# First chunk's B ahead of its C, and another order of SyncE's transfers, in a Mamba block with a routed FFN

### What does this kernel compute?

```python
def layernorm(x, eps=1e-5): ...                      # over the 128 features

def mamba(x, ...):                                   # per sequence of 1024 tokens, DI=256, DS=16, DR=64
    h = layernorm(x) * norm_w + norm_b
    xi, z = split(h @ in_proj_w.T)
    u = silu(causal_conv4(xi) + conv_b)
    dt, B, C = split(u @ x_proj_w.T, [64, 80])       # 64 | 16 | 16
    dt = softplus(dt @ dt_proj_w.T + dt_proj_b)
    A = -exp(A_log)
    # for every token t, channel d, state n:
    #   h[d,n] = exp(dt[d]*A[d,n]) * h[d,n] + dt[d]*u[d]*B[n];   y[d] = sum_n h[d,n]*C[n]
    y = scan(dt, u, B, C) + u * D
    return (y * silu(z)) @ out_proj_w.T + x

def ffn(x, ...):                                     # 9 paths of width 32, one chosen per token
    xm = mix of each token with its two neighbours
    paths = (xm @ W1 + b1) @ W2 + b2
    best = argmax(tanh(xm @ Wo1 + bo1) @ Wo2 + bo2)
    return layernorm(x + paths[best]) * gamma + beta

x = layernorm(x + mamba(x));  x = layernorm(x + ffn(x))
```

### What does the change do?

The first chunk's B and C came in one replication of four transfers with one semaphore. Now B is replicated right after its store, on a semaphore of its own, and C follows after the stores of dt and dt*u of the second block. The second chunk's B and C are replicated right after their store, ahead of that chunk's dt and dt*u. The late weights, one transfer of 800 KB behind chunk 0's rows, become two: the output projection's (wo) behind the second chunk's B and C, the rest behind the second chunk's rows. In chunks 1 to 4, dt*u of the second block is stored after the first block has been replicated, and no longer ahead of it. On TensorE, project_b(0) stands ahead of the sum of unit 0 and no longer behind it.

```diff
--- before.py
+++ after.py
@@ -258,6 +258,7 @@
         wz_loaded = sem("wz_loaded")
         convr_loaded = sem("convr_loaded")
         mid_loaded = sem("mid_loaded")
+        wo_loaded = sem("wo_loaded")
         tail_loaded = sem("tail_loaded")
         pads_ready = sem("pads_ready")
         warm_ready = sem("warm_ready")
@@ -278,6 +279,7 @@
         bc_stored = sem("bc_stored")
         dt_stored = [sem(f"dt_stored{k}") for k in range(BLK)]
         du_stored = [sem(f"du_stored{k}") for k in range(BLK)]
+        first_b_loaded = sem("first_b_loaded")
         bc_loaded = [sem(f"bc_loaded{c}") for c in range(NC)]
         dt_loaded = [[sem(f"dt_loaded{c}_{k}") for k in range(BLK)] for c in range(NC)]
         du_loaded = [[sem(f"du_loaded{c}_{k}") for k in range(BLK)] for c in range(NC)]
@@ -411,21 +413,33 @@
                 sp.dma_start(bc_dram[c].rearrange("n (w t) -> (n w) t", w=2 * NG),
                              xd[DR:DR + 2 * DS, c % 2, 0:CH[c]]).then_inc(bc_stored, 16)
 
+            def spread_bc(c, cols, loaded):
+                for n in range(NP):
+                    sp.dma_start(bc_rep[DW * n:DW * (n + 1), c % 2, cols],
+                                 bc_dram[c][n:n + 1, cols].broadcast_to([DW, cols.stop - cols.start])
+                                 ).then_inc(loaded, 16)
+
             def replicate_bc(c):
                 sp.wait_ge(bc_stored, 16 * (c + 1))
                 if c >= 2:
                     sp.wait_ge(pool_prod, pool_made(W * (c - 1) - 1))
                     sp.wait_ge(cmul_done, W * (c - 1))
-                cols = slice(0 if c == 0 else len(DVE_N) * CH[c], 2 * NG * CH[c])
-                for n in range(NP):
-                    sp.dma_start(bc_rep[DW * n:DW * (n + 1), c % 2, cols],
-                                 bc_dram[c][n:n + 1, cols].broadcast_to([DW, cols.stop - cols.start])
-                                 ).then_inc(bc_loaded[c], 16)
-
-            def store_rows(c, k):
+                spread_bc(c, slice(len(DVE_N) * CH[c], 2 * NG * CH[c]), bc_loaded[c])
+
+            def replicate_first_b():
+                sp.wait_ge(bc_stored, 16)
+                spread_bc(0, slice(0, NG * CH[0]), first_b_loaded)
+
+            def replicate_first_c():
+                spread_bc(0, slice(NG * CH[0], 2 * NG * CH[0]), bc_loaded[0])
+
+            def store_dt(c, k):
                 cols = slice(k * CH[c], (k + 1) * CH[c])
                 sp.wait_ge(*dt_made(c, k))
                 sp.dma_start(dt_dram[c][k].rearrange("d (j t) -> (d j) t", j=J), dtv[:, cols]).then_inc(dt_stored[k], 16)
+
+            def store_du(c, k):
+                cols = slice(k * CH[c], (k + 1) * CH[c])
                 sp.wait_ge(du_ready, du_count(c, k))
                 sp.dma_start(du_dram[c][k].rearrange("d (j t) -> (d j) t", j=J), duv[:, cols]).then_inc(du_stored[k], 16)
 
@@ -458,18 +472,26 @@
                         store(c)
                     if q == before(c, "PROJ_DBL"):
                         store_bc(c)
-                        if c != 1:
+                        if c == 0:
+                            replicate_first_b()
+                        else:
                             replicate_bc(c)
+                        if c == 1:
+                            sp.dma_start(tail[:, 0:BLK * DM], tail_in[:, 0:BLK * DM]).then_inc(wo_loaded, 16)
                     if q == before(c, "POOL_SOFT"):
-                        for k in range(1 if c == 0 else 0, BLK):
-                            store_rows(c, k)
-                        for k in range(BLK):
-                            if (c, k) != (0, 0):
-                                replicate_rows(c, k)
-                            if (c, k) == (1, 0):
-                                replicate_bc(c)
+                        if c > 0:
+                            store_dt(c, 0)
+                            store_du(c, 0)
+                        store_dt(c, 1)
                         if c == 0:
-                            sp.dma_start(tail[:, :], tail_in).then_inc(tail_loaded, 16)
+                            store_du(c, 1)
+                            replicate_first_c()
+                        else:
+                            replicate_rows(c, 0)
+                            store_du(c, 1)
+                        replicate_rows(c, 1)
+                        if c == 1:
+                            sp.dma_start(tail[:, BLK * DM:], tail_in[:, BLK * DM:]).then_inc(tail_loaded, 16)
             sp.wait_ge(bc_stored, 16 * NC)
             for k in range(BLK):
                 sp.wait_ge(dt_stored[k], 16 * (NC - 1 + k))
@@ -601,7 +623,7 @@
 
                 if 0 in ks:
                     if c == 0:
-                        pe.wait_ge(tail_loaded, 16)
+                        pe.wait_ge(wo_loaded, 16)
                     take("out", c)
                     pe.wait_ge(x_loaded[0 if c == 0 else 1 if c == 1 else 2], 16)
                 cols = bank_of("out", c)[:, :].rearrange("p (i m) -> p i m", m=DM)
@@ -636,6 +658,8 @@
 
             def hidden_block(dst, c, cols):
 
+                if c == FFNS[0]:
+                    pe.wait_ge(tail_loaded, 16)
                 if c < NC - 1:
                     pe.wait_ge(*freed("mix", c))
                     return mm(dst, w1[:, cols], mixed_of(c), start=True, stop=True)
@@ -751,6 +775,8 @@
             project_z(0)
             for q in range(2 * STEPS):
                 s, odd = q // 2, q % 2
+                if q == FIRST_B:
+                    project_b(0)
                 if not odd and 0 <= s - SUM_LAG < UNITS:
                     sum_states(s - SUM_LAG)
                 for c in range(1, NC):
@@ -786,8 +812,6 @@
                 for c in range(1, NC):
                     if q == before(c, "PROJ_DBL"):
                         project_dbl(c)
-                if q == FIRST_B:
-                    project_b(0)
                 for c in range(2, NC):
                     if q == before(c, "PROJ_XA"):
                         project_xa(c)
@@ -1045,7 +1069,7 @@
                 c, k, n = unit(s)
                 first = min(i for i in range(NG) if i not in DVE_N)
                 if n == first:
-                    pool.wait_ge(bc_loaded[c], 16 * NP)
+                    pool.wait_ge(*((first_b_loaded, 16 * NP) if c == 0 else (bc_loaded[c], 16 * NP)))
                     pool.wait_ge(du_loaded[c][k], 16 * NP)
                 if s >= ST_RING * NG:
                     pool.wait_ge(cmul_done, s - ST_RING * NG + 1)
@@ -1183,7 +1207,7 @@
                 if s == 0:
                     dve.wait_ge(pads_ready, 1)
                     dve.wait_ge(rep_full, 2)
-                    dve.wait_ge(bc_loaded[0], 16 * NP)
+                    dve.wait_ge(first_b_loaded, 16 * NP)
                 if s < NG:
                     tt(segments(s)[:, :, 1:], first_rep(by_bank),
                        bc_of(0)[:, 0, n, :].unsqueeze(1).broadcast_to([P, J, CH[0]]), ALU.mult).then_inc(dve_prod, 1)
```

### Where does the old version spend its time?

The page is one execution under the profiler, slowest core; times in us unless marked ns, Lnnn a source line. Parts: engine busy times, 40 slices in busy tenths (PEclk is TensorE's granted clock), DMA queues, the critical chain, the costliest instruction groups (busy, mean ns, idle before and its releaser), DMA issues.

```text
span 182.6 us, 2608 instructions; the slowest of 8 cores (178.5 to 182.6 us)
## 1 busy us (share of the span) xinstructions
PE 141.2 (77%) x774; PEld 87.5 (48%) x774; DVE 133.0 (73%) x237; ACT 131.9 (72%) x297; POOL 124.1 (68%) x101
## 2 busy tenths in 40 slices
PE   6899978999562799593797558996797968679760
PEld 2337954567260356271445323662543754448640
DVE  5086298785549999659997746999998499663443
ACT  3434799985997768996679799467977196935942
POOL 0309434696879799999999999979979477400000
PEclk9999995559968559968589785799758796966785
DMA  5700759598877960096970004473000000000010
GB/s 46 232 1 4 175 93 230 136 197 209 200 166 197 231 137 0 7 155 154 230 185 2 0 5 101 80 130 56 0 0 4 0 16 13 0 5 28 15 31 14
DMA packets 10000, 15.91 MB, mean 87 GB/s; under 512 B 2561, under 2 KB 7297, under 8 KB 9986
## 3 DMA queue, kind: packets, MB, share of 16 engines
q1 hardware_dynamic: 9986, 15.75, 39.1%
HBM read 13.15 MB, written 2.59 MB: 86 GB/s over the span
## 4 chain that ended last, share of the span: by engine, by line
PE 23%; ACT 22%; DVE 18%; issue 15%; POOL 14%; DMA 6%; SPq 1%; DVEq 0%; POOLq 0%; ACTq 0%
DVE st L1216 9%; ACT dec L889 8%; POOL yc L1074 7%; POOL st L1053 5%; PE bank L614 3%; ACT L959 3%; DMA head<-in_head 3%; PE bank L641 2%; DMA bc_rep<-bc_rows 2%; DVE st L1199 2%; PE bank L633 2%; PE bank L610 2%; PE dec L646 2%; POOL duv L1085 1%; ACT L972 1%
## 5 line engine op out<-in xcount | busy, mean ns | idle before, releaser
L1216 DVE TENSOR_TENSOR_SCAN st<-dec,st 128x996 f32<-128x996 f32 (+2 forms) x40 | 73.8, 1858 | 13.8 <-ACT dec L889 13.6
L1074 POOL TENSOR_TENSOR yc<-st,bc_rep 128x992 f32<-128x992 f32 (+2 forms) x39 | 70.0, 1805 | 16.0 <-DVE st L1216 16.0
L889 ACT ACTIVATE dec<-dt_rep,head 128x248 f32<-128x248 f32 (+2 forms) x156 | 59.1, 421 | 7.6 <-DVE st L1216 7.4
L1053 POOL TENSOR_TENSOR st<-du_rep,bc_rep 128x992 f32<-128x992 f32 (+2 forms) x18 | 35.6, 1980 | 0.0
L596 PE MATMUL by_bank<-yc,mid 128*32 128x248 f32 (+2 forms) x320 | 26.2, 415 | 1.5 <-POOL yc L1074 1.5
L1199 DVE TENSOR_TENSOR st<-du_rep,by_bank 128x992 f32<-128x992 f32 (+2 forms) x18 | 18.1, 1005 | 3.8 <-DMA du_rep<-du_rows 2.1
L502 PE MATMUL bank<-ht,wcx 128*128 128x248 f32 (+1 forms) x64 | 15.2, 396 | 0.0
L898 ACT ACTIVATE rs<-mv,eps 128x2 f32<-128x2 f32 (+2 forms) x14 | 4.1, 292 | 14.7 <-DVE mv L1237 9.5
L596 PEld LDWEIGHTS by_bank<-yc,mid 128*32 128x32 f32 x320 | 7.8, 121 | 13.5 <-issue 7.8
L502 PEld LDWEIGHTS bank<-ht,wcx 128*128 128x128 f32 x64 | 12.5, 219 | 3.1 <-issue 1.6
L641 PE MATMUL bank<-xm,tail 128*128 128x256 f32 (+3 forms) x18 | 7.5, 534 | 3.7 <-ACT u L825 3.1
(11 more groups left out here) (168 smaller groups left out, 241.5 us busy)
## 6 DMA issues: line engine op xcount, KB each, us to landing
dt_rep<-dt_rows SPq DMA_DIRECT2D x24, 124.0 KB, 3.5
du_rep<-du_rows SPq DMA_DIRECT2D x24, 124.0 KB, 3.9
bc_rep<-bc_rows SPq DMA_DIRECT2D x12, 186.0 KB, 4.4
tail<-in_tail SPq DMA_DIRECT2D x1, 800.0 KB, 6.7
dt_rows<-dtv SPq DMA_DIRECT2D x6, 124.0 KB, 2.6
du_rows<-duv SPq DMA_DIRECT2D x6, 124.0 KB, 2.1
bc_rep<-bc_rows SPq DMA_DIRECT2D x4, 156.0 KB, 3.5
dt_rep<-dt_rows SPq DMA_DIRECT2D x8, 62.0 KB, 2.8
```

Of the source, the lines that this page charges most:

```text
L889: last = activate(cols[:, j, 1:], times[:, j, :], ACT.Exp, scale=a_cols[:, J * k + j, n:n + 1])
L1053: tt(segments(s)[:, :, 1:], replicas(du_rep, c)[:, :, k, :], bc_of(c)[:, 0, n, :].unsqueeze(1).broadcast_to([P, J, CH[c]]), ALU.mult).then ...
L1074: tt(products_of(s), segments(s)[:, :, 1:], bc_of(c)[:, 1, n, :].unsqueeze(1).broadcast_to([P, J, CH[c]]), ALU.mult).then_inc(cmul_done, 1)
L1216: nc.vector.tensor_tensor_scan(states, dec[s % 2][:, 0:size], states, 0.0, ALU.mult, ALU.add).then_inc(scan_done, 1)
```

### How long did it take before?

| | |
|---|---|
| median of 3 runs | 187.3 us (187.02 to 187.77) |
| profiled execution, its own time | 184.41 us |
| its span on the slowest core (core 2) | 182.6 us |
| spans of the eight cores | 178.5 to 182.6 us |
| busy on core 2 | PE 141.2, DVE 133.0, ACT 131.9, POOL 124.1 us |
| granted TensorE clock, 22 to 36 us and 36 to 52 us | 0.71 and 0.82 |
| GpSimd (POOL) busy, 66 to 110 us | 44.0 of 44 us |
| DMA engines busy, 36 to 66 us | 0.87 to 0.88 |

### What happened to the run time?

Slower: a run takes 1.2% more time than it did.

The median of 20 runs is 187.02 us, against 186.85 us for the kernel before in 20 runs; the means are 186.92 +- 0.22 and 186.29 +- 0.33 us. The ratio is 1.0121, with a 95% interval of 1.007 to 1.0172: the change makes the kernel slower, by 1.2% by this ratio and by 0.3% by the means. The forecast was 186.1 us and a gain of 0.6%.

A forecast was written before the change was run, and what follows sets the result against it. The prediction took the kernel to be bound, where the change acts, by the start of its scan, with VectorE idle 3.52 us until B and C land. Sum: 187.3 - 1.2 = 186.1 us, range 184.4 to 187.7 us.

The forecast's parts named there:

- the wait for chunk 1's dt*u: VectorE's wait of 2.09 us at chunk 1, claimed to lie under the ScalarE chain ahead of that chunk's decays.
- the way to the other side: Chunk 1's B and C ahead of its dt and dt*u: 2.09 us wait grows by 3 us; 188.4 us; slower 0.12.
- the gain at the front: First chunk's start on VectorE: with B landing earlier, the first product moves from 22.43 to about 21.2 us, gaining 1.2 us.
- the replication of dt*u on TensorE: Ahead of the first product: claimed to end last, at 21.08 us, after B lands at 20.5 to 21 us.
- a gapless TensorE: TensorE nearly gapless from 30.05 us to chunk 2's convolution, leaving about 1.0 us of gain at chunk 1's first scan.
- The weights leaving the way: Late weights no longer ahead of chunk 1's dt*u, though B and C come ahead of it; no size given.

### Why was the prediction wrong?

**The main cause is the place of the second chunk's B and C, which the prediction saw but priced at nothing.** The prediction said that the wait for chunk 1's dt*u lay under ScalarE's longer chain, and named its growth only as the way to the other side, at 12%. With B and C of chunk 1 put back behind the first block's rows, and everything else of the change kept, the mean span of the cores falls from 182.09 +- 0.15 to 181.30 +- 0.14 us, which is the kernel before (181.49 +- 0.09 us) within the error. Done alone in the kernel before, the same move makes the mean span 2.26 us longer and the time 2.2% longer; part of that comes from the late weights, which there stand right in front. So the rival that the prediction named is what happened, at another size: the wait for dt*u grew by 1.4 us as the mean of the cores (1.8 to 3.1 us), not by 3 us, and the rival's 188.4 us has no sum behind it (187.3 us plus 3 us less a slack of 1.97 us is 188.3 us, and the gain at the front isn't taken off).

The mechanism is a queue. SyncE stores dt, waits for the store, and then issues four replications. The store is 124 KB, but behind 744 KB of B and C it lands late: on one core (core 7) it took 5.6 us to land, against 3.6 us before and 1.9 us with B and C put back, and its replication went out at 37.83 us instead of 34.85 us, from a store issued at 32.2 us both times. With the change SyncE waited 1.4 to 4.2 us for this store on all eight cores, with B and C put back on none. As the mean of the cores the replication went out at 36.52 us instead of 33.78 us, and VectorE's product that needs dt*u started at 43.59 us instead of 41.33 us. The Trainium skill, page "DMA: Bandwidth & Descriptors", section "Queues, rings and completion order", says that on each DMA engine the descriptors of one queue are consumed in ring order; by that rule a small store waits for the large transfers issued before it, and the trace agrees in that its landing took 5.6 us behind them and 1.9 us ahead of them.

**The slack was read from one core, the wrong one.** On core 2, the only one the prediction looked at, chunk 1's first scan came 1.97 us behind the end of VectorE's own work (46.96 and 48.93 us), since the convolution of chunk 2 had taken 4.71 us there:

```profile
45.80 1.16 DVE L1199 TENSOR_TENSOR st<-du_rep,by_bank 128x992 f32<-128x992 f32 x1
48.93 2.23 DVE L1216 TENSOR_TENSOR_SCAN st<-dec,st 128x996 f32<-128x996 f32 x1 [1.96 <-ACT dec L889]
```

On core 7 the convolution took 3.62 us and the slack was 0.36 us, and on five of the eight cores it was under 0.5 us:

```profile
47.09 2.23 DVE L1216 TENSOR_TENSOR_SCAN st<-dec,st 128x996 f32<-128x996 f32 x1 [0.36 <-ACT dec L889]
```

From the product that waits for dt*u to that scan VectorE has three instructions back to back, so the scan moved with dt*u on such cores. After the change three cores of the eight started that product later than 44.5 us, where none had before.

**The gain at the front was nearly right, its way to the end was not.** B alone landed earlier: the first product moved from 22.34 to 21.38 us as the mean of the cores, 0.96 us, where 1.2 us was forecast, and the fifth by 1.87 us. B still landed last on seven of eight cores, where the forecast had the replication of dt*u on TensorE end last. The second step that failed is that a gapless TensorE would carry about 1.0 us of this to chunk 1. The fourth scan, which follows the fifth product, started only 0.40 us earlier: it waits for its decays from ScalarE. TensorE in turn wasn't gapless: before the convolution of chunk 2 it waited 0.39 to 2.92 us for a product of VectorE on six of eight cores, against two of eight before. At the seventh scan (the ninth is chunk 1's first) 0.46 us was left in the profiled execution of the change. Over the three profiled kernels without the early B the seventh scan starts at 39.24 us on average, and over the five with it at 39.01 us: 0.2 us. Between stands the chain of chunk 1's own projections (convolution, activation, projection, dt, softplus), which starts at 20.3 us as the mean of the cores (20.4 us after) from inputs that B has nothing to do with, and ScalarE's own work in its fixed order. Before, ScalarE waited for a scan of VectorE there on all eight cores, 0.35 to 1.98 us. After, three cores still did, two waited for this chain (0.26 and 0.30 us) and three waited for nothing. So ScalarE could start the softplus of chunk 1 only 0.40 us earlier as the mean of the cores. Core 7, ScalarE ahead of that softplus, before (the decays wait 1.21 us for a scan) and then after (the table load waits for the dt projection on TensorE):

```profile
29.51 0.71 ACT L889 ACTIVATE dec<-dt_rep,head 128x156 f32<-128x156 f32 x2 [1.21 <-DVE st L1216]
```

```profile
29.44 1.28 ACT L882 ACT_TABLE_LOAD   x1 [0.26 <-PE bank L580]
```

With the early B and the early project_b(0) alone in the kernel before, the first product started 0.97 us earlier and the mean span was 181.54 +- 0.23 us against 181.49 +- 0.09 us: nothing that can be told from the error reaches the end, and what was left at the seventh scan, 0.2 us, would be within it. In the profiled executions the convolution of chunk 2 started 0.58 us earlier after the change but took 4.61 us instead of 3.90 us as the mean of the cores, and ended at 42.19 us against 42.07 us. That this convolution, at the lower clock on more cores, takes the gain back over all runs is not shown: with half of that convolution left out in both kernels, the early B was still worth nothing (180.87 +- 0.16 against 180.70 +- 0.11 us).

**The weights leaving the way was a gain that the prediction left out of the sum.** With them put back, the changed kernel's mean span was 0.86 us longer. In the kernel before they stood ahead of chunk 1's store of B and C, but nobody waited there for that store; once B and C are to be replicated early, SyncE itself waits for it: 3.8 to 4.9 us on the eight cores when only this was changed in the kernel before, 1.2 to 1.7 us with the change.

**What stays open:** the later store of the second block's dt*u in chunks 1 to 4 was not tried by itself. The changed kernel with chunk 1's B and C put back differs from the kernel before with the early B alone by this order and by the place of the weights; the mean spans are 181.30 +- 0.14 and 181.54 +- 0.23 us, so the two together are worth less than the error, unless one hides the other. How the delay at dt*u comes to the end of the kernel isn't followed up step by step either: in the profiled executions, putting chunk 1's B and C back moved the ninth scan by only 0.3 us, and it is the spans over all runs that show the 0.8 us. In the profiled execution the lag behind the kernel before, 0.5 us at chunk 1's last scan, was 1.2 us at the first scan of chunk 2; but the kernels with the old order of these stores show about the same step from that execution of the kernel before (early B alone: 0.2 and 0.7 us), so it isn't evidence against the new order.

### What carries over to other kernels?

In a queue that one engine issues and waits on in order, price a moved transfer by what it puts in front of the next small store that somebody must see landed, and not by its own landing alone. Read slack on several cores before you call a wait covered: 1.97 us on one core was 0.36 us on another, in one execution. An input that comes earlier is worth only the time until the next chain that doesn't depend on it; look for that chain's start and end before you carry a gain past it.

### What did the runs show of the hardware?

Half the bytes saved only a sixth of the time. From the first issue of the four replications to the first product it was 5.56 us with 156 KB each and 4.62 us with 78 KB each, as the mean of eight cores; on core 2 it was 5.48 and 5.10 us.

The same matmuls took almost twice as long on one core as on another in one execution, at half the granted clock. Half of the convolution of chunk 2, in the kernel before with the other half left out, on core 0:

```profile
36.60 1.94 PE L503 MATMUL bank<-ht,wcx 128*128 128x248 f32 x8
```

and on core 5:

```profile
38.39 3.68 PE L503 MATMUL bank<-ht,wcx 128*128 128x248 f32 x8
```

The granted clock was 1.00 on core 0 (36.6 to 38.5 us) and 0.50 on core 5 (38.4 to 42.0 us), which are the levels of 2.4 and 1.2 GHz. The clock didn't follow how busy TensorE was at that moment. On core 5 the clock was 1.00 while TensorE stood idle from 28.0 to 29.4 us, fell at about 29.8 us, and stayed at 0.50 to 42.0 us with TensorE busy without a gap. On core 0 it was 0.50 from 32.0 to 34.5 us, with TensorE busy to 34.07 us and then idle for 1.13 us, and 1.00 from 34.5 us, still within that idle time. The spans of the cores of one execution of that kernel went from 177.8 to 184.2 us, more than any part of this change is worth. The Trainium skill, page "TensorE: Matmul & The Clock Gate", section "Part 1: The HAM clock gate", also has the clock at two levels only, and warns that what a kernel gets at its start varies from run to run; the trace agrees in that cores with the same program got different clocks in the same stretch.
